# Three layer norms in a fused FFN, attention, FFN kernel: inverse root on GpSimd, normalising shared with ScalarE, stage seams reordered

**Profile.** The page is one execution under the profiler, slowest core; times in us unless marked ns, Lnnn a source line. Parts: engine busy times, 40 slices in busy tenths (PEclk is TensorE's granted clock), DMA queues, the critical chain, the costliest instruction groups (busy, mean ns, idle before and its releaser), DMA issues.

```text
span 547.3 us, 8452 instructions
## 1 busy us (share of the span) xinstructions
PE 514.2 (94%) x2988; PEld 392.9 (72%) x2988; DVE 451.4 (82%) x955; ACT 219.5 (40%) x339; POOL 104.7 (19%) x98
## 2 busy tenths in 40 slices
PE   5589999998888999999999999999999889999995
PEld 5378999997565666666666665656588679999995
DVE  6668898988857698989899998989744668898986
ACT  2353444443245544443534343544300453444441
POOL 4563443510023000000000000000070013434410
PEclk9698999999897999999999999999999998999999
DMA  7911011000000000000000000000030001111002
GB/s 257 417 49 44 36 56 57 1 2 1 0 1 0 2 0 1 1 1 1 0 1 1 1 1 0 2 1 1 29 125 1 1 3 56 38 56 40 0 2 78
DMA packets 9249, 18.67 MB, mean 34 GB/s; under 512 B 1280, under 2 KB 3328, under 8 KB 9088
## 3 DMA queue, kind: packets, MB, share of 16 engines
q1 hardware_dynamic: 8928, 18.22, 9.8%
q10 hardware_dynamic: 288, 0.02, 0.0%
HBM read 17.20 MB, written 1.05 MB: 33 GB/s over the span
## 4 chain that ended last, share of the span: by engine, by line
PE 87%; DVE 9%; ACT 2%; issue 1%; DMA 1%; POOL 0%; SPq 0%; DVEq 0%
PE ps L227 20%; PE ps L228 18%; PE ps L229 18%; PE ps L531 12%; PE ps L637 5%; PE ps L553 5%; PE ps L503 3%; DVE x L903 2%; PE ps L506 1%; PE ps L406 1%; PE ps L364 1%; DVE xT_lo L852 1%; PE ps L373 1%; DVE m_lo L909 1%; PE ps L472 1%
## 5 line engine op out<-in xcount | busy, mean ns | idle before, releaser
L751 ACT ACTIVATE pr<-ps 128x1024 f32<-128x1024 f32 (+1 forms) x96 | 77.5, 813 | 114.6 <-PE ps L229 113.9
L903 DVE SCALAR_TENSOR_TENSOR x<-ps,g_now,x 128x256 f32<-128x256 f32 x256 | 105.9, 475 | 17.1 <-PE ps L229 16.9
L300 POOL TENSOR_TENSOR w_hi<-w_raw,ones 128x512 fp32r<-128x512 f32 x36 | 38.7, 1074 | 360.6 <-DMA w_raw<-in_ffn 231.5
L227 PE MATMUL ps<-w_hi,m_hi 128*128 128x256 f32 x288 | 82.6, 287 | 6.4 <-DVE m_lo L909 6.4
L229 PE MATMUL ps<-w_hi,m_lo 128*128 128x256 f32 x288 | 82.5, 287 | 0.0
L228 PE MATMUL ps<-w_lo,m_hi 128*128 128x256 f32 x288 | 82.5, 287 | 0.0
L531 PE MATMUL ps<-pr,vv 128*64 128x512 f32 (+3 forms) x384 | 72.2, 497 | 0.0
L680 ACT CAST m_hi<-mm 128x512 fp32r<-128x512 f32 x72 | 44.8, 622 | 60.9 <-PE ps L229 60.7
L674 ACT ACTIVATE mm<-ps 128x512 f32<-128x512 f32 x72 | 43.1, 599 | 58.8 <-PE ps L229 55.7
L227 PEld LDWEIGHTS ps<-w_hi,m_hi 128*128 128x128 f32 x288 | 55.9, 194 | 10.4 <-DVE m_lo L909 5.2
L909 DVE TENSOR_TENSOR m_lo<-mm,m_hi 128x512 fp32r<-128x512 f32 x72 | 62.1, 865 | 0.9
(11 more groups left out here) (125 smaller groups left out, 889.4 us busy)
## 6 DMA issues: line engine op xcount, KB each, us to landing
w_raw<-in_ffn SPq DMA_DIRECT2D x36, 256.0 KB, 2.6
wo<-in_wo SPq DMA_DIRECT2D x1, 2048.0 KB, 13.7
x<-in_x SPq DMA_DIRECT2D x8, 128.0 KB, 2.8
out<-x SPq DMA_DIRECT2D x8, 128.0 KB, 1.9
uq<-in_uq SPq DMA_DIRECT2D x1, 512.0 KB, 6.0
uk<-in_uk SPq DMA_DIRECT2D x1, 512.0 KB, 6.8
qr<-in_qr SPq DMA_DIRECT2D x1, 512.0 KB, 7.7
qs<-in_qs SPq DMA_DIRECT2D x1, 512.0 KB, 8.5
```

What stands on the lines that cost most here:

```text
L227: nc.tensor.matmul(o, ah, bh, start=start, stop=False, skip_group_check=True)
L300: nc.gpsimd.tensor_tensor(w_hi[:, slot, :], w_raw[:, slot, :], ones[:, 0:1].to_broadcast([P, EW]), ALU.mult).then_inc(w_cut[f], 1)
L751: nc.scalar.activation(pr[:, g % NPB, :, 0:w], ps[g % 2][:, :, 0:w], ACT.Exp, scale=SCALE).then_inc(exp_done, 1)
L903: nc.vector.scalar_tensor_tensor(out=x[:, t, :], in0=unit_out(m, b), scalar=0.5 if j is None else g_now[:, t, j:j + 1], in1=x[:, t, :], op ...
```

**Old kernel.**

| what | value |
|---|---|
| time, median of 3 runs | 545.32 us (545.12 to 546.63) |
| the profiled execution | 549.03 us, span 547.3 us |
| TensorE (PE) busy | 514.2 us (94% of the span) |
| VectorE (DVE) busy | 451.4 us (82%) |
| ScalarE (ACT) busy | 219.5 us (40%) |
| GpSimd (POOL) busy | 104.7 us (19%) |
| chain that ended last | PE 87%, DVE 9%, ACT 2%, issue 1%, DMA 1% |

**Reference program.**

```python
x = x + 0.5 * ffn(layernorm(x))        # x: 1024 tokens x 256
x = x + attention(layernorm(x))
x = x + 0.5 * ffn(layernorm(x))        # same weights as the first ffn

layernorm(x) = (x - mean(x)) / sqrt(var(x) + 1e-5)
ffn(x): sum_e gelu(x @ up_e) @ down_e over 2 shared experts, plus
        16 routed experts (256 -> 128 -> 256), each scaled by its gate;
        gate = softmax(x @ W_router), kept for the 2 largest, 0 elsewhere
attention(x): 16 heads; c_Q = x @ W_DQ.T, c_KV = x @ W_DKV.T (both 64 wide)
        q = [c_Q @ W_UQ.T, rope(c_Q @ W_QR.T)]   # 128 + 64 per head
        k = [c_KV @ W_UK.T, rope(x @ W_KR.T)]
        causal softmax(clip(q @ k.T, -80, 80) / sqrt(192)) @ (c_KV @ W_UV.T), then W_O
```

**Modification.** The inverse root of a half becomes one `pow` with -0.5 on GpSimd, which also makes the shift (minus mean times inverse root); VectorE only adds the epsilon. ScalarE normalises the odd tiles, and for the attention norm all four tiles of the first half, as scale times x plus shift. A half is turned into four banks, so its tiles no longer wait for each other's split. In the first FFN both halves are normalised before any FFN work, and the first two units use the same expert. In the last FFN the first shared unit's `down` stands ahead of the second half's transposes, and routing starts after more of the shared units' work. Ahead of attention, the statistics of the first half are taken one unit earlier, the 16 fill-in pairs go, the two `make_b` products use other banks and the second moves behind `project(1)`, and the values are turned in two halves. ScalarE's functions are called once on a spare element ahead of two stages.

```diff
-FIRST = [(j, half) for half in range(2) for j in range(E_SH)]
+FIRST = ([(j, half) for j in range(E_SH) for half in range(2)], [(j, half) for half in range(2) for j in range(E_SH)])
...
-WARM = 16
+WARM = 12
...
+def on_scalar(l, t):
+
+    return t % 2 == 1 or (l == 1 and t < HT)
+
+
+def normalised(l, t):
+
+    return sum(on_scalar(l, i) == on_scalar(l, t) for i in range(t + 1))
...
-        def tr_ps(t):
-            return ps[3][:, t % 2, 0:D]
+        def tr_ps(l, t):
...
+            pair = {(0, 0): (3, 0), (0, 1): (1, 3), (1, 0): (3, 0), (1, 1): (3, 1), (2, 0): (2, 3), (2, 1): (3, 1)}[l, t // HT]
+            return ps[pair[t % HT // 2]][:, t % 2, 0:D]
...
-        first_pair_ps = [(ps[3][:, 0, :], ps[3][:, 1, :]), (ps[0][:, 0, :], ps[3][:, 1, :]),
-                         (ps[1][:, 0, :], ps[1][:, 1, :]), (ps[2][:, 1, :], ps[1][:, 1, :])]
+        first_pair_ps = [(ps[0][:, 0, :], ps[0][:, 1, :]), (ps[2][:, 0, :], None),
+                         (ps[3][:, 1, :], ps[2][:, 0, :]), (ps[3][:, 0, :], None)]
...
-            pool.wait_ge(consts, 4)
+            def inverse_roots(l, half):
+
+                w = slice(half * HT, (half + 1) * HT)
+                pool.wait_ge(ln[l]["mean_ready"], half + 1)
+                nc.gpsimd.tensor_scalar(minus_mean[:, w], mv[:, w, 0], -1.0, None, ALU.mult)
+                pool.wait_ge(ln[l]["var_ready"], half + 1)
+                nc.gpsimd.tensor_tensor(rstd[:, w], rs_a[:, w], minus_half[:], ALU.pow).then_inc(ln[l]["rstd_ready"], 1)
+                pool.wait_ge(ln[l]["rstd_ready"], half + 1)
+                nc.gpsimd.tensor_tensor(shift[:, w], minus_mean[:, w], rstd[:, w], ALU.mult
+                                        ).then_inc(ln[l]["shift_ready"], 1)
+
+            pool.wait_ge(consts, 5)
+            inverse_roots(0, 0)
+            inverse_roots(0, 1)
...
             experts_loop(0)
+            inverse_roots(1, 0)
+            inverse_roots(1, 1)
+            pool.wait_ge(ln[1]["shift_ready"], 2)
...
             experts(1)
+            inverse_roots(2, 0)
+            inverse_roots(2, 1)
             experts_loop(1)
...
-                    pe.wait_ge(ln[l]["xn_ready"], t + 1)
-                    if t >= 2:
-                        pe.wait_ge(ln[l]["xlo_ready"], t - 1)
+                    pe.wait_ge(ln[l]["xn_by_scalar" if on_scalar(l, t) else "xn_by_vector"], normalised(l, t))
+                    if t >= HT and (l > 0 or t >= HT + 2):
+                        pe.wait_ge(ln[l]["xlo_ready"], 2 if l == 0 else HT)
+                    if l == 1 and t == 2:
+                        pe.wait_ge(fs[0]["x_done"], in_x(NU - 1))
+                    if l == 1 and t == HT + 2:
+                        pe.wait_ge(b_used, 1)
                     for c in range(NC):
-                        ins = nc.tensor.transpose(tr_ps(t)[:, c * P:(c + 1) * P], xn[:, t % HT, c * P:(c + 1) * P],
+                        ins = nc.tensor.transpose(tr_ps(l, t)[:, c * P:(c + 1) * P], xn[:, t % HT, c * P:(c + 1) * P],
                                                   ident[:])
...
-                pe.wait_ge(ln[2 * f]["xlo_ready"], HT)
-                shared_up(0)
-                shared_up(1)
-                if f == 1:
-
-                    warm(WARM // 2, ps[0][:, 0, 0:P])
-                norm_T(2 * f, HT, NT)
-                pe.wait_ge(ln[2 * f]["xlo_ready"], NT)
-                pe.wait_ge(wr_split, 1)
-                logits_T(0)
-                logits_T(1)
-                shared_up(2)
-                down(0, 0, FIRST[0][0])
+                def shared_down(n):
+                    down(n, n % 2, FIRST[f][n][0])
+
+                if f == 0:
+                    pe.wait_ge(ln[0]["xlo_ready"], HT)
+                    shared_up(0)
+                    pe.wait_ge(ln[0]["xlo_ready"], NT)
+                    shared_up(1)
+                    pe.wait_ge(wr_split, 1)
+                    logits_T(0)
+                    logits_T(1)
+                    shared_up(2)
...
+                else:
+                    pe.wait_ge(ln[2]["xlo_ready"], HT)
+                    shared_up(0)
+                    shared_up(1)
+                    shared_down(0)
+                    norm_T(2, HT, NT)
+                    shared_down(1)
+                    pe.wait_ge(ln[2]["xlo_ready"], NT)
+                    logits_T(0)
+                    logits_T(1)
+                    shared_up(2)
...
+                def turn_values(half):
+
+                    pe.wait_ge(kk_ready, half + 1)
+                    for t in range(HT):
+                        ins = nc.tensor.transpose(ps[3][:, half, t * DL:(t + 1) * DL],
+                                                  kk[0:DL, (half * HT + t) * P:(half * HT + t + 1) * P],
+                                                  ident[0:DL, 0:DL])
+                    ins.then_inc(v_done, 1)
+
+                norm_T(1, 0, HT)
+                pe.wait_ge(fs[0]["x_done"], in_x(NU))
                 make_b(0)
-                norm_T(1, 0, HT)
                 pe.wait_ge(kvq_split, 1)
                 project(0)
-                pe.wait_ge(fs[0]["x_done"], in_x(NU))
-                make_b(1)
-                pe.wait_ge(alo_ready, 2)
-                warm(WARM, ps[2][:, 1, 0:P])
                 norm_T(1, HT, NT)
 
-                pe.wait_ge(ln[1]["xlo_ready"], NT)
                 pe.wait_ge(qr_split, 3)
+                pe.wait_ge(kr_ready, 1)
                 pe.wait_ge(cq_ready, 1)
                 unit(0, 0, *first_pair_ps[0])
-                pe.wait_ge(kr_ready, 1)
                 unit(0, 1, *first_pair_ps[1])
                 project(1)
+                make_b(1)
                 pe.wait_ge(ql_done, 2)
                 pe.wait_ge(klo_ready, 1)
                 pe.wait_ge(fhi_ready, 2)
                 pe.wait_ge(flo_ready, 2)
                 scores(0)
+                pe.wait_ge(kr_ready, 2)
+                scores(1)
+                pe.wait_ge(b_used, 2)
+                turn_values(0)
                 pe.wait_ge(cq_ready, 2)
-                pe.wait_ge(kr_ready, 2)
                 unit(0, 2, *first_pair_ps[2])
+                pe.wait_ge(v_ready, 1)
                 unit(0, 3, *first_pair_ps[3])
-
-                pe.wait_ge(kk_ready, 2)
-                for t in range(NT):
-                    ins = nc.tensor.transpose(ps[2][:, 0, t * DL:(t + 1) * DL], kk[0:DL, t * P:(t + 1) * P],
-                                              ident[0:DL, 0:DL])
-                ins.then_inc(v_done, 1)
-                pe.wait_ge(qu_done, 3)
-                pe.wait_ge(qs_done, 2)
-                scores(1)
-                pe.wait_ge(v_ready, 1)
...
+                            if p == 0 and j == 2:
+                                pe.wait_ge(v_ready, 2)
                         unit(p + 1, j)
+                        if p == 0 and j == 1:
+                            pe.wait_ge(qs_done, 3)
+                            turn_values(1)
...
+            warm(WARM // 4, ps[2][:, 0, 0:P])
+            norm_T(0, HT, NT)
...
+            def normalise_tokens(l, half):
+
+                for t in range(half * HT, (half + 1) * HT):
+                    if on_scalar(l, t):
+                        sc.wait_ge(ln[l]["shift_ready"], half + 1)
+                        if t >= HT:
+                            sc.wait_ge(ln[l]["xT_done"], t - HT + 1)
+                        nc.scalar.activation(xn[:, t % HT, :], x[:, t, :], ACT.Identity, bias=shift[:, t:t + 1],
+                                             scale=rstd[:, t:t + 1]).then_inc(ln[l]["xn_by_scalar"], 1)
...
+                normalise_tokens(1, 0)
...
                 take_b(0)
-                norm_hi(1, 0)
+                nc.scalar.activation(spare[:], ones[:, 0:1], ACT.Exp)
+                normalise_tokens(1, 1)
                 queries_high(0)
-                take_b(1)
                 norm_hi(1, 1)
                 keys_high(0)
                 high(0, 0)
                 high(0, 1)
                 queries_high(1)
+                take_b(1)
+                expo(0)
+                expo(1)
+                take_values(0)
+                high(0, 2)
                 keys_high(1)
-                expo(0)
-                high(0, 2)
-                sc.wait_ge(v_done, 1)
-                nc.scalar.copy(vv[:], ps[2][:, 0, :].rearrange("p (t w) -> p t w", w=DL)).then_inc(v_ready, 1)
                 high(0, 3)
-                expo(1)
...
+            sc.wait_ge(consts, 5)
+            nc.scalar.activation(spare[:], ones[:, 0:1], ACT.Gelu)
+            for half in range(2):
+                normalise_tokens(0, half)
+                norm_hi(0, half)
...
-                    count(nc.vector.bn_aggr(mv[:, t, :], bst[:, t, :]))
-                ve.wait_ge(dve_step, steps[0])
-
-                var, r, a = mv[:, w, 1], rstd[:, w], rs_a[:, w]
-                step(nc.vector.tensor_scalar(a, var, EPS, None, ALU.add))
```

(149 more changed lines are left out.)

20 lines of the change are left out of this document (12 added, 8 removed).

**Outcome.** The edit saved 3.0% of the run time.

| | before | after |
|---|---|---|
| time, median | 545.35 us (545.12 to 546.63, 4 runs) | 528.88 us (528.27 to 529.77, 4 runs) |
| ratio to before | | 0.9695, 95% interval 0.9674 to 0.9715 |
| the profiled execution | 549.03 us, span 547.3 us | 529.77 us, span 528.0 us |
| TensorE busy | 514.2 us | 504.2 us |
| VectorE busy | 451.4 us | 439.8 us |

The change saves 16.5 us; the forecast was 19 us. The profiled execution of before was 3.7 us over its median, so the spans differ by more, 19.3 us.

A forecast was written before the change was run, and what follows sets the result against it. TensorE was taken to bound the kernel over most of the span, with lost time movable at three seams. The terms 6 + 11 + 2 = 19 us gave 526 us, with 517 to 536 us for 8 times in 10.

The forecast's parts named there:

- the attention seam: Stretch into attention: fill-in work leaves, first-half tiles are normalised early on ScalarE, work fills TensorE's waits; 11 us in all.
- the first seam: Start of the kernel: power on GpSimd and both halves normalised first start the router's product some 6 us sooner; 6 us.
- three terms: Into attention: projection and transposes close up 8 to 10 us, 2.9 us of lost clock speed, against about 1 us holding TensorE.
- half clock: Between 160 and 172 us: TensorE idles 3.1 us, then runs at clock 0.51 for 6 us, 2.9 us of lost speed.
- the early statistics: Before attention: statistics now stand ahead of the last unit's split and can hold TensorE for about 1 us.
- The first term: Into attention: with first-half tiles normalised on ScalarE during the last accumulations, projection and transposes close up by 8 to 10 us.
- the other two: Into attention: 2.9 us of speed lost at clock 0.51, and about 1 us of TensorE held by statistics ahead of a split.
- The feared case: Power on GpSimd takes several microseconds at each of six uses, clock stays near 0.51; ends at 548 us; slower: 0.03.
- The last seam: Last norm: a down product replaces TensorE's 1.7 us idle and fill-in work; later router may give some back; 2 us.

**Why the prediction was right in direction and near in size.**

The forecast was 526 us (517 to 536), the time is 528.88 us against 545.35 us. It named the attention seam as the largest source, and that holds. Its gain at the first seam did not come as argued, and inside the attention seam three terms were off by amounts that happened to cancel. The stretches below are cut at the A product (the weights `uk` times `uq`, which opens attention), at the first unit (the first queries of a head pair), at the first values product and at the output projection.

**The attention seam is the main cause.** With this seam alone put back as it was (its order, its roots and normalising on VectorE, its fill-in work), the kernel took 539.52 us: 10.6 us of the 16.5 us returned (by the ratios to the kernel before, 0.9865 against 0.9695). The forecast had 11 us net. The gain lies between the A product and the first unit, 24.0 us before and 10.8 us after. Two things make it up in the kernel with the seam put back, where it is 22.3 us: five idle times of TensorE, 5.4 us, most of them ended by VectorE's accumulations and low parts, and the second `make_b` with the fill-in work, 5.6 us.

**That the sum for this seam came out near is partly luck.** The forecast added 8 to 10 us for projection and transposes closing up and 2.9 us of half clock, and took off 1 us for the early statistics. In the profiled executions, the stretch from the A product to the first unit gave 13.2 us, all from the first unit to the output projection 1.0 us (241.2 against 240.2 us), and the early statistics cost 2.3 us, together 11.9 us. The first term was too small, the other two too favourable.

**Part of the seam's gain is not the fill-in work.** With only that work and the second `make_b` back in their old place, the first unit starts 6.1 us later, but the kernel took 532.75 us, 3.9 us more (1.6 us by the ratios, which is within the noise). Where the second scores product and its exponential stand is worth about as much: late, the kernel took 532.81 us, with a new wait of 4.70 us for the exponential.

**The half clock around the first values products was priced too high.** The forecast counted 2.9 us for 6 us at a clock of 0.51. The new kernel still has 3.7 us at 0.54 there, right after TensorE idled 1.76 us for a rotated query. But neither the fill-in work nor that wait decides it: the kernel with the statistics one unit later has the same code here and no fill-in work, idled 1.77 us for the same query, and ran on at a clock of 1.00. Nor did the half clock cost much: at full clock TensorE reached the next scores product sooner and then waited 1.24 us for an exponential, and from the first values product to the output projection it took 223.4 us instead of 223.7 us. The rows of the kernel with later statistics:

```profile
157.70:163.00 5.30, 4.06 (x19) 2.43 (x19) 4.62 (x8) 2.01 (x4) 1.91 (x2) 1.00 0.00 0
...
160.69 0.50 PE L241 MATMUL ps<-q_hi,kk_hi 128*128 128x512 f32 x1 [1.24 <-ACT pr L824]
```

The two levels are 1.2 and 2.4 GHz. The Trainium skill's page "TensorE: Matmul & The Clock Gate", section "What's actually happening", says that the array's clock is halved by default and that activity releases it. The traces agree in part: 0.54 followed the idle time in one execution and 1.00 came in the loop after it, but 1.00 followed the same idle time in another.

**The first seam is the step that failed.** The argument was that normalising both halves first makes the router's product some 6 us earlier, and that this is the gain. The router's product did start 4.6 us earlier (18.95 us against 23.56 us), and its gates were in use 4.65 us earlier (41.75 against 46.40 us). But the product's start is not what sets the gates: in the new kernel and four others with the same code up to the gates it started between 17.3 and 19.0 us, and the gates came at 41.2 to 41.8 us whichever it was. The forecast overlooked what runs beside the router: GpSimd splits the attention weights from 23.4 to 33.9 us. `r_a`, a router operation of VectorE on 128x128 elements, took 2.43 us beside a split and 0.29 us without; the low part queued behind the router kept TensorE waiting for 4.35 us, and 3.75 us at a clock of 0.50 followed. With those splits moved behind the expert loop the wait was 0.46 us, the gates came at 34.70 us, and the kernel took 520.27 us, 8.6 us less than the change itself. Of these, 4.2 us lie between the router's product and the gates; for the 2.8 us ahead of the product and the rest no cause is shown. The Trainium skill's "GPSIMD Engine Reference", section "Key points", says that GpSimd shares its SBUF interfaces with VectorE and contends with instructions "with two SBUF inputs". This trace agrees: `r_a` reads two tensors and stretched from 0.29 to 2.43 us, while the reduce behind it, which reads one, took 0.28 us beside GpSimd's next operation and also where GpSimd was idle.

**The price of the early statistics was under-estimated, and so was what it buys.** The forecast said that they hold TensorE for about 1 us. The wait for the last unit's low part is 2.29 us, and 1.01 us with the statistics one unit later, so 1.3 us, but the A product starts 2.2 us later in all. This is where the lead of the first seam went: 4.65 us at the gates, 2.3 us at the A product, and 4.6 us there with the statistics later. They buy the first transposes at once, and the balance is nil: the kernel with later statistics took 528.32 us.

**The power on GpSimd pays.** The feared case was that it takes several microseconds. It takes 1.04 to 1.13 us for a half, and with the eleven VectorE steps put back (2.2 us in a row at the first half of the first norm) the kernel took 534.40 us, 5.5 us more (4.3 us by the ratios). The forecast folded this into the seams.

**The last seam was close.** From the output projection to the first use of the gates it takes 56.6 us before and 53.3 us after, 3.3 us for a forecast of 2 us, and 53.3 to 54.0 us in the kernels with the root, the fill-in work or the attention seam put back. No run put this seam's own order back, so which part of it pays is open.

The effects overlap and do not add up: 10.6, 5.5, 3.9 and 3.9 us are each the loss from one thing put back, and the first holds parts of the others. The turning into four banks, ScalarE's share of the normalising at the first and last norm, and its calls on a spare element have no run of their own, and the later splits were not tried with the old order.

**What to carry to other kernels.**

At a seam between stages, write down which engine's result the bottleneck engine waits for next, and take small operations of other purposes out of the queue ahead of it: here eleven root steps of about 2.2 us ahead of such results cost 5.5 us (4.3 us by the ratios). Before an order is moved, look also at what the third engine does at the new time: GpSimd's one-off splits beside the router cost 4.2 us or more, about as much as the seam's reordering won at the gates (4.65 us). An early start that only moves a wait from one place to the next, like the early statistics, is worth nothing. And lost clock is lost time only where the engine would not have waited anyway: 3.7 us at 0.54 cost about 0.3 us here.

**What the runs showed of the hardware that was not expected.**

- A VectorE operation with two SBUF inputs can take eight times as long beside a GpSimd operation (`r_a`, 128x128: 2.43 us against 0.29 us), and it ended just after it: the split ran from 31.52 to 33.90 us, `r_a` from 31.62 to 34.05 us.
- `pow` on GpSimd for 128x4 elements takes 1.04 to 1.13 us, a plain multiplication there 0.20 us in five of six uses, 0.71 us in the sixth.
- The granted clock differs between executions in stretches with equal code: 1.00, 1.00, 0.72, 0.72 and 0.62 between 12 and 18 us in five kernels that do not differ up to there, and 1.00 or 0.54 after the same idle time of 1.76 to 1.77 us.
